# Rotation terms summed by VectorE in the PSUM bank, and four weighed steps of 32 in unsplit fp32

## The chip, the cores and the metric

The kernel runs on one core of one Trainium2 chip. The metric is the device time of one execution, in microseconds (us). One execution was also taken by the profiler. Its engines are TensorE (PE, with weight loads shown apart as PEld), VectorE (DVE), ScalarE (ACT), GpSimd (POOL) and SyncE (SP).

## The reference

Two transformer-like layers in fp32 over 2048 x 128 activations; the change touches the attention of the first. Cut to what matters there, with the sizes of the kernel (16 heads of 64, 2048 tokens, 64 latent channels):

```python
h = (x - mu) * rsqrt(var + eps) * ln_scale + ln_bias
c_q, c_kv = h @ w_down_q.T, h @ w_down_kv.T
q, k, v = heads(c_q @ w_up_q.T), heads(c_kv @ w_up_k.T), heads(c_kv @ w_up_v.T)
q, k = rope(q), rope(k)            # e*cos - o*sin, e*sin + o*cos
scores = q @ k.T / sqrt(64)
attn = softmax(scores)
out = merge(attn @ v) @ w_out.T + x
```

## The kernel before

`latents` makes the latent vectors and loads the weights. `heads` then works through 16 heads. A head has 4 groups of 512 queries (g), a group 8 steps, a step two key tiles of 128: 32 steps a head, 512 in all (`ALL`). The work of a step n is, engine by engine:

- TensorE: `score(n, i)` for the two tiles, two fp16 matmuls of 512 columns each (L558, L559), with the keys split in a high and a low part; then `weigh(n - 4, i)`, the sum of values weighted by the probabilities of four steps before (`LAG`). There each of the 4 query tiles takes three fp16 matmuls: high probabilities with high values (L577), high with low (L579), low with high (L581); 24 in a step. The 65th column of the values is one and gives the softmax's sum.
- ScalarE: `exponentials(n)` reads each score bank twice, once into fp16 `probs_hi` (L406) and once into fp32 `probs` (L407).
- GpSimd: `low_half(n)` subtracts the two into fp16 `probs_lo` (L372), 128x1024 a step.

Between these, a plan (`aux_units`) sets smaller units into the steps, each in one of three PSUM banks `aux` (`AUX`), filled by TensorE (`fill`) and emptied by VectorE (`empty`) in the same order; `aux_full` and `aux_free` count them. In a head:

- "rope", 8 rotations (4 of keys for the next head, in steps 0, 3, 7 and 10; 4 of queries, in steps 4, 12, 20 and 28). Each has two units, the projection and the swapped projection (L506, L507). VectorE multiplies one by the cosine and the other by the sine into `rope_term` (L433). GpSimd adds the two terms into `roped` (`rope_add`, L358). ScalarE copies that to fp16 (`high_halves`, L393, L394), and GpSimd subtracts the copy for the low half (`rope_low`, L366).
- "max", 64 tiles of plain scores (L522), of which VectorE takes row maxima (L447), two in a step and ahead of the group that uses them.
- "shift", once a group, in steps 4, 12, 20 and 28: VectorE reduces the partial maxima (`negated_maxima`, L462), TensorE waits for that (`shift_ready`) and turns the result (L527), VectorE copies it into the query operand (L450).
- "v", twice a head, in steps 17 and 19: values of the next head, copied to fp16 (L441) and their low part (L443).
- "norm", "turn" and "out", once a group: VectorE divides by the sum (L470, L472); for odd heads TensorE transposes (L532) and multiplies by the output weights in fp32 (L539).

Each engine works its instructions in the order of this plan. In step 4 of each group's eight, VectorE has in its queue: normalise, maxima, query cosine, query sine, `negated_maxima`, shift. Four lines of the plan say where they fall:

```python
    return -25 if g == 0 else KPAIR * g - 20
            plan += [(KPAIR * g - 12.5 + n / 2, "max", (g, n)) for n in range(NCH * QT)]
            plan += [(KPAIR * g - 3.5, "shift", g), (end, "norm", g)]
        plan += [(STEPS * h - 15 + 2 * i, "v", (h, i)) for i in range(2)]
```

Of the kernel before, what the change touches and what calls it, by code (L numbers as in the profile page):

```python
# [8 lines left out]
F32 = mybir.dt.float32  # L9
# [4 lines left out]
ALU = mybir.AluOpType  # L14
# [108 lines left out]
def latents(nc, dram, x, ident, keep):  # L123
    with ExitStack() as ctx:
# [19 lines left out]
        with nc.Block() as block:  # L144
# [32 lines left out]
            def _(dve):  # L177
                own = Order(dve, own_sem)
                for m in range(2):
                    dve.memset(keep["k_b"][m][LAT0:LAT0 + 1, :], 1.0)  # L180
                    dve.memset(keep["v"][m][:, :, DH0:DH0 + 1], 1.0)
                dve.wait_ge(x_in, 16)
# [76 lines left out]
VECTOR_STEPS = ()  # L259


def by_vector(n):

    return n % 16 in VECTOR_STEPS


def vector_tiles(n):

    return 2 * sum(by_vector(i) for i in range(n))


def pool_steps(n):

    return sum(not by_vector(i) for i in range(n))
# [36 lines left out]
def heads(nc, dram, x, keep):  # L311
    with ExitStack() as ctx:
# [5 lines left out]
        v = keep["v"]  # L318
        probs = sb("probs", [P, WIDE, 2, CH], F32)
        probs_hi = sb("probs_hi", [P, SLOTS, 2, CH], F16)  # L320
        probs_lo = sb("probs_lo", [P, SLOTS, 2, CH], F16)
        term = [[sb(f"rope_term{i}{j}", [P, CH], F32) for j in range(2)] for i in range(2)]
# [9 lines left out]
        (aux_full, aux_free, rope_sum, hi_ready, lo_ready, shift_ready, scores_ready, probs_ready, pool_low,  # L332
          vector_low, probs_used, inv_ready, norm_ready, v_own) = (
            sem(n) for n in ("aux_full", "aux_free", "rope_sum", "hi_ready", "lo_ready", "shift_ready",
                             "scores_ready", "probs_ready", "pool_low", "vector_low", "probs_used",
                             "inv_ready", "norm_ready", "v_own"))
# [6 lines left out]
        rope_no = {r: n for n, r in enumerate(ropes)}  # L343

# [5 lines left out]
        with nc.Block() as block:  # L350
            @block.gpsimd
            def _(pool):
                def rope_add(r):
                    kind, h, c = ropes[r]
                    pool.wait_ge(aux_free, unit_no["rope", (kind, h, c, 1)] + 1)
                    if r >= ROPED:
                        pool.wait_ge(lo_ready, r - ROPED + 1)
                    pool.tensor_tensor(roped[r % ROPED][:], term[r % 2][0][:], term[r % 2][1][:], ALU.add  # L358
                                       ).then_inc(rope_sum, 1)

# [8 lines left out]
                def low_half(n):  # L369
                    slot, wide = n % SLOTS, pool_steps(n) % WIDE  # L370
                    pool.wait_ge(probs_ready, 2 * n + 2)
                    pool.tensor_tensor(probs_lo[:, slot], probs[:, wide], probs_hi[:, slot], ALU.subtract  # L372
                                       ).then_inc(pool_low, 1)

                work = [(math.floor(rope_at(*rope)) + 1.5, "add", r) for r, rope in enumerate(ropes)]
                work += [(math.floor(rope_at(*rope)) + 3.5, "rope_low", r) for r, rope in enumerate(ropes)]
                work += [(n + 1, "low", n) for n in range(ALL) if not by_vector(n)]
                for _, kind, n in sorted(work):
                    if kind == "add":
                        rope_add(n)  # L380
                    elif kind == "rope_low":
                        rope_low(n)
                    else:
                        low_half(n)

            @block.scalar
            def _(act):
                def high_halves(r):
                    kind, h, c = ropes[r]
                    a, b, cols = chunk(kind, h, c)  # L390
                    act.wait_ge(rope_sum, r + 1)
# [4 lines left out]
                def exponentials(n):  # L396
                    slot, wide = n % SLOTS, pool_steps(n) % WIDE
                    if n >= SLOTS:
                        act.wait_ge(probs_used, n - SLOTS + 1)
                    if not by_vector(n) and pool_steps(n) >= WIDE:  # L400
                        act.wait_ge(pool_low, pool_steps(n) - WIDE + 1)
                    for i in range(2):
# [4 lines left out]
                        act.activation(bank if by_vector(n) else probs[:, wide, i], bank, ACT.Exp,  # L407
# [4 lines left out]
                for _, kind, n in sorted(work):  # L412
                    if kind == "exp":
# [5 lines left out]
            def _(dve):  # L419
                def empty(kind, arg):  # L420
# [6 lines left out]
                    if kind == "rope":  # L427
                        of, h, c, part = arg
                        r = rope_no[of, h, c]
                        if r >= 2:  # L430
                            dve.wait_ge(rope_sum, r - 1)
# [1479 lines left out]
```

## Time and profile before

| | us |
|---|---|
| median of 3 runs (lowest to highest) | 2524.74 (2518.95 to 2532.47) |
| the profiled execution | 2521.56 |
| its span, first to last instruction | 2519.8 |

Busy time over the span, in us: PE 2161.3 (86%), PEld 1281.7 (51%), DVE 1761.0 (70%), ACT 1747.7 (69%), POOL 1992.6 (79%). The heads take the stretch from about 60 to 1456 us of the span; the rest is the latents before them and the other three layers behind.

Busy time is what the records cover. Matmuls are pipelined and drawn to a modelled end, so a record is longer than the distance to the next one's start; idle time that is shown before a record counts from the end of the last. The chain of work that ended last covers only the last few per cent of this span, so it is not used. PEclk is the clock granted to TensorE as a share of 2.4 GHz.

### The profile page before, as it was taken

How to read it: one execution, taken by the hardware profiler on the slowest of the kernel's cores; microseconds unless marked ns; L12 is line 12 of the kernel's file. 1: busy time of each engine (PE TensorE's matmuls, PEld its weight loads, DVE VectorE, ACT ScalarE, POOL GpSimd, SP SyncE). 2: the span in 40 equal slices, each digit the busy share in tenths (PEclk: the TensorE clock that was granted, in tenths of full speed). 3: DMA queues.
4: the chain of work that ended last, by engine and by line, in shares of the span. 5: the costliest groups of instructions: out<-in, count | busy, mean ns of one | idle time of the engine just before them, and what ended most of it. 6: DMA issues, size and time to landing. Idle time of an engine off the chain costs nothing. (4 is left out here: it accounts for less than half of the span.)

```text
span 2519.8 us, 57597 instructions
## 1 busy us (share of the span) xinstructions
PE 2161.3 (86%) x22908; PEld 1281.7 (51%) x22908; DVE 1761.0 (70%) x3370; ACT 1747.7 (69%) x3518; POOL 1992.6 (79%) x1374
## 2 busy tenths in 40 slices
PE   2899999999999999999999969883888898888877
PEld 1355556556556555565565646541344444444444
DVE  7877777777777777777777459968777666666314
ACT  1588888888878878888888826552567665765552
POOL 3799999999999999999999916505777777776600
PEclk9899999999999999999999959985599988987889
DMA  3000000000000000000000001011111111111101
GB/s 137 1 2 2 2 2 2 2 2 2 2 2 2 2 2 2 2 2 2 2 2 2 2 13 27 26 36 33 39 26 27 27 27 26 26 27 24 26 3 38
DMA packets 37189, 39.58 MB, mean 16 GB/s; under 512 B 16240, under 2 KB 25664, under 8 KB 36160
## 3 DMA queue, kind: packets, MB, share of 16 engines
q0 software_dynamic: 16384, 16.81, 3.3%
q1 hardware_dynamic: 20544, 19.15, 2.4%
q8 instruction: 180, 2.95, 0.5%
q14 instruction: 81, 0.66, 0.1%
HBM read 34.35 MB, written 1.57 MB: 14 GB/s over the span
## 5 line engine op out<-in xcount | busy, mean ns | idle before, releaser
L372 POOL TENSOR_TENSOR probs_lo<-probs,probs_hi 128x1024 f16<-128x1024 f32 x512 | 1080.9, 2139 | 6.4 <-ACT probs L407 6.2
L447 DVE TENSOR_REDUCE part_max<-aux 128x1 f32<-128x512 f32 x1024 | 697.5, 689 | 244.0 <-PE aux L522 241.6
L406 ACT ACTIVATE probs_hi<-scores 128x512 f16<-128x512 f32 x1024 | 623.5, 609 | 163.3 <-PE scores L559 130.8
L1344 POOL DMA_INDIRECT far<-key_table,placeT x512 | 507.5, 991 | 255.6 <-issue 154.7
L407 ACT ACTIVATE probs<-scores 128x512 f32<-128x512 f32 x1024 | 628.9, 614 | 0.0
L577 PE MATMUL acc<-v,probs_hi 128*128 128x65 f16 x4096 | 451.0, 193 | 2.1 <-POOL probs_lo L372 2.1
L579 PE MATMUL acc<-v,probs_hi 128*128 128x64 f16 x4096 | 452.4, 195 | 0.0
L581 PE MATMUL acc<-v,probs_lo 128*128 128x65 f16 x4096 | 450.7, 193 | 0.0
L558 PE MATMUL scores<-q_a,k_a 128*128 128x512 f16 x1024 | 391.5, 382 | 53.2 <-ACT probs L407 53.1
L577 PEld LDWEIGHTS acc<-v,probs_hi 128*128 128x128 f16 x4096 | 384.7, 97 | 75.6 <-POOL probs_lo L372 2.4
L579 PEld LDWEIGHTS acc<-v,probs_hi 128*128 128x128 f16 x4096 | 381.6, 97 | 76.3 <-issue 1.1
L522 PE MATMUL aux<-k_a,q_a 128*128 128x512 f16 x1024 | 393.2, 385 | 4.7 <-ACT k_a L394 2.1
L559 PE MATMUL scores<-q_b,k_b 65*128 65x512 f16 x1024 | 391.6, 382 | 0.0
L581 PEld LDWEIGHTS acc<-v,probs_lo 128*128 128x128 f16 x4096 | 382.9, 99 | 0.0
L1363 ACT ACTIVATE farT<-a_turn 64x512 f32<-64x512 f32 x128 | 75.7, 591 | 166.2 <-PE a_turn L1525 165.9
L358 POOL TENSOR_TENSOR roped<-rope_term 128x512 f32<-128x512 f32 x128 | 163.2, 1275 | 26.7 <-DVE rope_term L433 26.7
L558 PEld LDWEIGHTS scores<-q_a,k_a 128*128 128x128 f16 x1024 | 100.3, 98 | 156.3 <-ACT probs L407 105.7
L559 PEld LDWEIGHTS scores<-q_b,k_b 65*128 65x128 f16 x1024 | 100.6, 98 | 107.5 <-issue 2.9
L522 PEld LDWEIGHTS aux<-k_a,q_a 128*128 128x128 f16 x1024 | 100.4, 98 | 83.4 <-DVE part_max L447 9.5
L802 POOL TENSOR_TENSOR e_hid_lo<-e_hid,e_hid_hi 128x512 f16<-128x512 f32 x64 | 74.2, 1160 | 63.3 <-ACT e_hid_hi L758 63.0
L1525 PE MATMUL a_turn<-ident,far 128*64 128x128 f32 x512 | 91.0, 307 | 32.7 <-DVE far L997 28.3
L1459 DVE SCALAR_TENSOR_TENSOR index<-relu,idx_w,index 128x512 f32<-128x512 f32 (+5 forms) x120 | 77.0, 642 | 53.9 <-ACT relu L1384 50.4
(280 smaller groups left out, 4000.6 us busy)
## 6 DMA issues: line engine op xcount, KB each, us to landing
far<-key_table,placeT POOLq DMA_INDIRECT x512, 2.4
e_w<-in_e_w SPq DMA_DIRECT2D x48, 64.0 KB, 1.9
w_stage<-in_wq SPq DMA_DIRECT2D x1, 1024.0 KB, 5.2
w_stage<-in_wq_sw SPq DMA_DIRECT2D x1, 1024.0 KB, 7.2
w_stage<-in_wk SPq DMA_DIRECT2D x1, 1024.0 KB, 5.0
w_stage<-in_wk_sw SPq DMA_DIRECT2D x1, 1024.0 KB, 5.0
cos<-in_cos SPq DMA_DIRECT2D x1, 1024.0 KB, 5.7
sin<-in_sin SPq DMA_DIRECT2D x1, 1024.0 KB, 7.7
```

Of the source, the lines that this page charges most:

```text
L358: pool.tensor_tensor(roped[r % ROPED][:], term[r % 2][0][:], term[r % 2][1][:], ALU.add).then_inc(rope_sum, 1)
L372: pool.tensor_tensor(probs_lo[:, slot], probs[:, wide], probs_hi[:, slot], ALU.subtract).then_inc(pool_low, 1)
L406: act.activation(probs_hi[:, slot, i], bank, ACT.Exp, scale=float(DH0) ** -0.5)
L407: act.activation(bank if by_vector(n) else probs[:, wide, i], bank, ACT.Exp, scale=float(DH0) ** -0.5).then_inc(probs_ready, 1)
L447: dve.tensor_reduce(part_max[g % 2][:, n % QT, n // QT:n // QT + 1], bank, AX.X, ALU.max).then_inc(aux_free, 1)
L522: ins = pe.matmul(bank, qa[g % QRING][:, t * P:(t + 1) * P], ka[h % 2][:, c * CH:(c + 1) * CH], start=True, stop=True)
L558: pe.matmul(out, ka[h % 2][:, keys], qa[g % QRING][:], start=True, stop=False)
L559: pe.matmul(out, kb[h % 2][:, keys], qb[g % QRING][:], start=False, stop=True).then_inc(scores_ready, 1)
L577: pe.matmul(out, probs_hi[:, n % SLOTS, i, queries], high, start=(kt == 0 and t == 0), stop=False, skip_group_check=True)
L579: pe.matmul(out[:, 0:DH0], probs_hi[:, n % SLOTS, i, queries], low, start=False, stop=False, skip_group_check=True)
L581: ins = pe.matmul(out, probs_lo[:, n % SLOTS, i, queries], high, start=False, stop=(kt == KT0 - 1), skip_group_check=True)
L1344: pool.indirect_dma_start(far[m][:, i, :], None, keep["table"], bass.IndirectOffsetOnAxis(ap=placeT[t % PLACES][:, i:i + 1], axis=0)).then ...
```

## The change

It does two things, both within the heads.

First, the rotation. The cosine product still goes to `term` in SBUF. The sine product is written back into its own PSUM bank, and VectorE itself adds `term` to it into `roped`, waiting for its own product (`rope_turned`) and for the low half of the rotation four before (`lo_ready`). GpSimd's `rope_add` is gone, and ScalarE's `high_halves` waits for VectorE. The bank comes free with the sum, not with the product.

Second, in steps 5, 13, 21 and 29 of each head (`WHOLE_STEPS`) there is one exponential a tile, in fp32, into `probs_whole` (a ring of 2), no low half, and `weigh` makes one fp32 matmul of 65 columns for each query tile in place of three fp16 ones: 8 in the step. They take the values from a further fp32 copy, `v_whole`, that VectorE writes at each "v" unit. Code for steps split by VectorE, of which there were none, is dropped.

```diff
+WHOLES = 2
+WHOLE_STEPS = (5, 13, 21, 29)
...
-        term = [[sb(f"rope_term{i}{j}", [P, CH], F32) for j in range(2)] for i in range(2)]
+        term = [sb(f"rope_term{i}", [P, CH], F32) for i in range(2)]
...
-                def rope_add(r):
-                    kind, h, c = ropes[r]
-                    pool.wait_ge(aux_free, unit_no["rope", (kind, h, c, 1)] + 1)
-                    if r >= ROPED:
-                        pool.wait_ge(lo_ready, r - ROPED + 1)
-                    pool.tensor_tensor(roped[r % ROPED][:], term[r % 2][0][:], term[r % 2][1][:], ALU.add
-                                       ).then_inc(rope_sum, 1)
...
-                work = [(math.floor(rope_at(*rope)) + 1.5, "add", r) for r, rope in enumerate(ropes)]
-                work += [(math.floor(rope_at(*rope)) + 3.5, "rope_low", r) for r, rope in enumerate(ropes)]
-                work += [(n + 1, "low", n) for n in range(ALL) if not by_vector(n)]
+                work = [(math.floor(rope_at(*rope)) + 3.5, "rope", r) for r, rope in enumerate(ropes)]
+                work += [(n + 1, "low", n) for n in range(ALL) if not whole(n)]
...
-                    act.wait_ge(rope_sum, r + 1)
+                    act.wait_ge(aux_free, unit_no["rope", (kind, h, c, 1)] + 1)
...
+                def whole_exponentials(n):
+                    m = whole_steps(n)
+                    if m >= WHOLES:
+                        act.wait_ge(probs_used, wholes[m - WHOLES] + 1)
+                    for i in range(2):
+                        tile = 2 * n + i
+                        act.wait_ge(scores_ready, tile + 1)
+                        act.activation(probs_whole[:, m % WHOLES, i], scores[tile % SCORES][:], ACT.Exp,
                                        scale=float(DH0) ** -0.5).then_inc(probs_ready, 1)
...
-                        table = keep["sin"] if part else keep["cos"]
-                        dve.tensor_tensor(term[r % 2][part][:], bank, table[:, c * CH:(c + 1) * CH], ALU.mult
-                                          ).then_inc(aux_free, 1)
+                        cols = slice(c * CH, (c + 1) * CH)
+                        if part == 0:
+                            dve.tensor_tensor(term[r % 2][:], bank, keep["cos"][:, cols], ALU.mult
+                                              ).then_inc(aux_free, 1)
+                        else:
+                            dve.tensor_tensor(bank, bank, keep["sin"][:, cols], ALU.mult).then_inc(rope_turned, 1)
+                            if r >= ROPED:
+                                dve.wait_ge(lo_ready, r - ROPED + 1)
+                            dve.wait_ge(aux_free, unit_no["rope", (of, h, c, 0)] + 1)
+                            dve.wait_ge(rope_turned, r + 1)
+                            dve.tensor_tensor(roped[r % ROPED][:], bank, term[r % 2][:], ALU.add
+                                              ).then_inc(aux_free, 1)
...
+                        dve.tensor_copy(v_whole[h % 2][:, tiles, 0:DH0], rows)
                         dve.tensor_copy(v[h % 2][:, tiles, 0:DH0], rows).then_inc(v_own, 1)
...
+                        if whole(n):
+                            ins = pe.matmul(out, probs_whole[:, m, i, queries], v_whole[h % 2][:, kt, :], start=first,
+                                            stop=last, skip_group_check=True)
+                            continue
```

VectorE's queue from the second "v" unit of a head to the shift, steps 19 and 20, with the semaphores that each instruction waits for, before:

```order
L441 CAST v<-aux 128x8x64 [waits probs_used,aux_full]
L443 TENSOR_TENSOR v<-aux,v 128x8x64 [waits v_own]
L447 TENSOR_REDUCE part_max<-aux 128x1 [waits aux_full]
L470 RECIPROCAL inv<-acc 128x4 [waits probs_used]
L472 TENSOR_TENSOR heads_out<-acc,inv 128x4x64 [waits inv_ready]
L447 TENSOR_REDUCE part_max<-aux 128x1 [waits aux_full]
L433 TENSOR_TENSOR rope_term<-aux,cos 128x512 [waits rope_sum,aux_full]
L433 TENSOR_TENSOR rope_term<-aux,sin 128x512 [waits rope_sum,aux_full]
L462 TENSOR_REDUCE shift<-part_max 128x4 [waits aux_free]
L450 CAST q_b<-aux 1x512 [waits aux_full]
```

and now:

```order
L453 COPY v_whole<-aux 128x8x64 [waits probs_used,aux_full]
L454 CAST v<-aux 128x8x64
L456 TENSOR_TENSOR v<-aux,v 128x8x64 [waits v_own]
L460 TENSOR_REDUCE part_max<-aux 128x1 [waits aux_full]
L483 RECIPROCAL inv<-acc 128x4 [waits probs_used]
L485 TENSOR_TENSOR heads_out<-acc,inv 128x4x64 [waits inv_ready]
L460 TENSOR_REDUCE part_max<-aux 128x1 [waits aux_full]
L437 TENSOR_TENSOR rope_term<-aux,cos 128x512 [waits aux_full]
L440 TENSOR_TENSOR aux<-aux,sin 128x512 [waits aux_full]
L445 TENSOR_TENSOR roped<-aux,rope_term 128x512 [waits rope_turned,aux_free,lo_ready]
L475 TENSOR_REDUCE shift<-part_max 128x4 [waits aux_free]
L463 CAST q_b<-aux 1x512 [waits aux_full]
```

The copy of the values stands ahead of the old one, the sine product goes to its bank, and the sum stands between it and the reduction to the shift.

TensorE's queue in one plain step before, from its scores to the start of the first weighed tile (three rows a query tile, eight times in the step):

```order
L558 MATMUL scores<-q_a,k_a 128x512
L559 MATMUL scores<-q_b,k_b 128x512
L558 MATMUL scores<-q_a,k_a 128x512
L559 MATMUL scores<-q_b,k_b 128x512
L522 MATMUL aux<-k_a,q_a 128x512
L577 MATMUL acc<-v,probs_hi 128x65
L579 MATMUL acc<-v,probs_hi 128x64
L581 MATMUL acc<-v,probs_lo 128x65
```

and now a step that weighs an unsplit one, entire:

```order
L557 MATMUL scores<-q_a,k_a 128x512
L558 MATMUL scores<-q_b,k_b 128x512
L557 MATMUL scores<-q_a,k_a 128x512
L558 MATMUL scores<-q_b,k_b 128x512
L525 MATMUL aux<-k_a,q_a 128x512
L579 MATMUL acc<-v_whole,probs_whole 128x65 x8
L525 MATMUL aux<-k_a,q_a 128x512
```

The 24 fp16 matmuls have become 8 in fp32; nothing else in the step has moved.

## Rows read from the trace of the kernel before

**Rows 1.** Busy time by stretch: head 6, head 7, one plain step (busy us (count) by engine; PEclk; DMA).
```profile
604.80:687.94 83.14, 77.28 (x1053) 48.33 (x1052) 62.87 (x103) 69.74 (x139) 83.14 (x48) 1.00 0.01 2
687.94:776.44 88.50, 81.67 (x1077) 51.77 (x1076) 64.97 (x106) 72.35 (x143) 88.07 (x51) 0.98 0.01 2
762.92:764.96 2.04, 2.04 (x31) 1.32 (x30) 1.38 (x2) 2.04 (x5) 2.04 (x2) 1.00 0.00 0
```

**Rows 2.** Timeline of GpSimd: start us, us, engine, line, operation, count.
```profile
760.05 10.49 POOL L372 TENSOR_TENSOR probs_lo<-probs,probs_hi 128x1024 f16<-128x1024 f32 x5
```

**Rows 3.** Groups by line, 70 to 1640 us, GpSimd: count | busy us, mean ns | idle.
```profile
L358 POOL TENSOR_TENSOR roped<-rope_term 128x512 f32<-128x512 f32 x125 | 159.4, 1275 | 6.5 <-DVE rope_term L433 6.5
...
L366 POOL TENSOR_TENSOR k_a<-roped,k_a 64x512 f16<-64x512 f32 x64 | 74.5, 1165 | 0.0
```

**Rows 4.** List of waits, 90 to 1448 us: us in total, times, longest.
```profile
ACT k_b L393 <- POOL roped L358: 57.6, 44, 2.3
...
PE scores L558 <- ACT probs L407: 53.1, 78, 2.6
...
PE aux L527 <- DVE shift L462: 48.1, 62, 1.3
...
ACT probs_hi L406 <- POOL probs_lo L372: 13.1, 14, 1.1
```

**Rows 5.** Timeline of VectorE, head 7, step 28: query rotation, shift.
```profile
767.51 0.68 DVE L433 TENSOR_TENSOR rope_term<-aux,sin 128x512 f32<-128x512 f32 x1
...
768.11 0.16 DVE L462 TENSOR_REDUCE shift<-part_max 128x4 f16<-128x16 f32 x1
```

**Rows 6.** Timeline of TensorE in the same step.
```profile
767.07 0.38 PE L507 MATMUL aux<-cq,wq_sw 128*128 128x512 f16 x1
...
767.28 0.19 PE L577 MATMUL acc<-v,probs_hi 128*128 128x65 f16 x1
...
767.62 0.19 PE L581 MATMUL acc<-v,probs_lo 128*128 128x65 f16 x1
...
768.42 0.38 PE L527 MATMUL aux<-ident,shift 128*1 128x128 f16 x4 [0.60 <-DVE shift L462]
```

**Rows 7.** Timeline of TensorE: an output product, the gate's fp32 matmuls.
```profile
795.08 0.38 PE L559 MATMUL scores<-q_b,k_b 65*128 65x512 f16 x1
...
795.30 1.05 PE L539 MATMUL aux<-w_out,headsT 128*128 128x128 f32 x8
...
1467.63 1.74 PE L906 MATMUL e_bank<-wg,e_xnT 128*128 128x16 f32 x14 [0.69 <-ACT e_xnT L737]
```

**Rows 8.** Timeline of VectorE, head 7, steps 19 and 20: values to shift.
```profile
744.19 0.69 DVE L441 CAST v<-aux 128x512 f16<-128x512 f32 x1
...
744.92 0.69 DVE L443 TENSOR_TENSOR v<-aux,v 128x512 f16<-128x512 f32 x1
...
745.53 0.68 DVE L447 TENSOR_REDUCE part_max<-aux 128x1 f32<-128x512 f32 x1
...
748.47 0.16 DVE L462 TENSOR_REDUCE shift<-part_max 128x4 f16<-128x16 f32 x1
```

**Rows 9.** Timeline of VectorE ahead of the first scores.
```profile
63.02 0.69 DVE L433 TENSOR_TENSOR rope_term<-aux,cos 128x512 f32<-128x512 f32 x1 [1.03 <-PE aux L507]
...
65.78 0.69 DVE L433 TENSOR_TENSOR rope_term<-aux,cos 128x512 f32<-128x512 f32 x1 [0.27 <-POOL roped L358]
...
74.83 9.65 DVE L447 TENSOR_REDUCE part_max<-aux 128x1 f32<-128x512 f32 x16
```

**Rows 10.** List of waits, 1440 to 1452 us.
```profile
PE acc L577 <- POOL probs_lo L372: 2.1, 2, 1.2
```

**Rows 11.** Timeline of TensorE, head 7, step 11: its longest wait.
```profile
720.74 0.39 PE L558 MATMUL scores<-q_a,k_a 128*128 128x512 f16 x1 [2.54 <-ACT probs L407]
```

**Rows 12.** Stretches behind that wait in head 7 and head 5; clock follows POOL.
```profile
722.60:725.60 3.00, 3.00 (x12) 1.09 (x10) 1.90 (x4) 2.85 (x7) 3.00 (x3) 0.50 0.00 0
550.80:553.80 3.00, 2.99 (x37) 1.67 (x33) 2.71 (x7) 3.00 (x7) 3.00 (x3) 1.00 0.00 0
```

More of the change, by code:

```diff
@@ L181, in _ @@
                     dve.memset(keep["v"][m][:, :, DH0:DH0 + 1], 1.0)
+                    dve.memset(keep["v_whole"][m][:, :, DH0:DH0 + 1], 1.0)
                 dve.wait_ge(x_in, 16)
@@ L258, with whole, whole_steps, split_steps @@
 QRING = 4
[L259 to L274, printed above, removed]
+WHOLES = 2
+WHOLE_STEPS = (5, 13, 21, 29)
+def whole(n):
+    return n % STEPS in WHOLE_STEPS
+def whole_steps(n):
+    return sum(whole(i) for i in range(n))
+def split_steps(n):
+    return sum(not whole(i) for i in range(n))
 def rope_at(kind, h, c):
@@ L343, in heads @@
         rope_no = {r: n for n, r in enumerate(ropes)}
+        wholes = [n for n in range(ALL) if whole(n)]
         def chunk(kind, h, c):
@@ L412, in _ @@
                 for _, kind, n in sorted(work):
-                    if kind == "exp":
+                    if kind == "exp" and whole(n):
+                        whole_exponentials(n)
+                    elif kind == "exp":
                         exponentials(n)
@@ L474, in normalise @@
                                       ).then_inc(norm_ready, 1)
[L476 to L488 removed]
+                dve.wait_ge(keep["rope_in"], 2 * 16)
+                for _, kind, arg in units:
+                    if kind == "norm":
                         normalise(arg)
@@ L549, in score @@
                     if tile >= SCORES:
[L550 to L554 removed]
+                        pe.wait_ge(probs_ready, tile - SCORES + 1)
                     key = 2 * (n % KPAIR) + i
@@ L576, in weigh @@
                         out = acc[g % 2][:, t * (DH0 + 1):(t + 1) * (DH0 + 1)]
-                        pe.matmul(out, probs_hi[:, n % SLOTS, i, queries], high, start=(kt == 0 and t == 0), stop=False,
+                        first, last = kt == 0 and t == 0, kt == KT0 - 1
+                        if whole(n):
+                            ins = pe.matmul(out, probs_whole[:, m, i, queries], v_whole[h % 2][:, kt, :], start=first,
+                                            stop=last, skip_group_check=True)
+                            continue
+                        pe.matmul(out, probs_hi[:, n % SLOTS, i, queries], high, start=first, stop=False,
                                   skip_group_check=True)
@@ L580, in weigh @@
                                   skip_group_check=True)
-                        ins = pe.matmul(out, probs_lo[:, n % SLOTS, i, queries], high, start=False,
-                                        stop=(kt == KT0 - 1), skip_group_check=True)
+                        ins = pe.matmul(out, probs_lo[:, n % SLOTS, i, queries], high, start=False, stop=last,
+                                        skip_group_check=True)
                     if i:
@@ L618, in layer0_attention @@
         keep["v"] = [sb(f"v{i}", [P, KT0, VW], F16) for i in range(2)]
+        keep["v_whole"] = [sb(f"v_whole{i}", [P, KT0, DH0 + 1], F32) for i in range(2)]
         for n in ("rope_in", "head_w_in"):
```

54 lines of the change are left out of this document (18 added, 36 removed).

## Prediction

> **What bounds the kernel now.** The change touches only the stage of the 16 heads, and there I read first the busy time in two neighbouring heads [rows 1]: head 6 takes 83.1 us and head 7 88.5 us, 85.8 on average, and GpSimd is busy in 171.2 of the 171.6 us. Neither TensorE (77.3 and 81.7) nor VectorE (62.9 and 65.0) nor ScalarE (69.7 and 72.4) comes near. So GpSimd looks like the bound. Its load agrees: five low halves in a row take 10.49 us, the last of them 2.13, so one follows another every 2.09 us; 32 of these, 8 rotation sums at about 1.22 and 8 rotation low halves at about 1.12 (durations of 1275 and 1165 ns, less the 0.05 by which records overlap) are 66.9 + 9.8 + 9.0 = 85.7 us a head [rows 2, 3].
>
> The second reading is how far below lies the next bound, since that is all that a lighter GpSimd can give. TensorE's busy share does not tell, as its records overlap. A plain step (two score tiles, two maxima tiles, one weighed step, no rotation) takes 2.04 us from its first score matmul to that of the next, with TensorE never idle [rows 1]. A head is 32 of these, 65.3 us; 16 rotation tiles of two matmuls at 0.216, 6.9; the values, 32 matmuls at 0.03, 0.9; four shifts of four matmuls at 0.055, 0.9; and, on average of odd and even heads, two turns of four transposes at 0.109 and two products of eight records at 0.111, 2.7. That is 76.7 us of issue.
>
> TensorE then waits at two places, seen in the list of waits [rows 4]. At score matmuls it waits for the exponentials 53.1 us in 78 times, and 0.16 us more each time, because a 512-column record is drawn 0.38 long while the next could start after 0.22 [rows 7]: 66 us over the stage, 4.1 a head. ScalarE is late there because GpSimd is: it waits 57.6 us for the summed rotation and 13.1 for a low half. **These waits are GpSimd's doing.** At the shift it waits for VectorE 48.1 us in 62 times, again plus 0.16: 3.8 a head. That wait is not GpSimd's doing. Before the shift of a group VectorE must finish the maxima, the normalisation and both rotation products that stand ahead of it in its queue [rows 5]: the sine product starts at 767.51, the reduction to the shift at 768.11, and TensorE, whose last matmul began at 767.62, goes on at 768.42 [rows 6]. Beyond its 76.7 of issue and these 3.8 the head takes another 5.3 us. I take 4.4 of them as GpSimd's, between the 4.1 that rows show and the 5.3. So the head free of GpSimd costs 85.8 - 4.4 = 81.4 us, no more than that below today's.
>
> **The change, part by part.**
> 1. GpSimd loses 8 sums and 4 low halves a head: 9.8 + 8.4 = 18.2 us, from 85.7 to 67.5. It stops being the bound. Worth 4.4 us a head, the waits named above, and no more.
> 2. Four weighed steps of 32 use unsplit fp32. They remove 24 fp16 matmuls and put 8 fp32 ones in. The 12 fp16 matmuls of a tile start between 767.28 and 767.62, 0.031 apart [rows 6], 0.73 us a step. An fp32 matmul is two records: the four of one output product are eight records in 1.05 us, the last drawn 0.275, so 0.111 apart [rows 7]. These stream 128 columns, and the new ones 65, so the question is whether streaming or loading the 128 weight columns sets the 0.111. The gate's fp32 matmuls stream only 16 columns against the same 128x128 weights, and 14 of them take 1.74 us with the last 0.26, 0.11 apart too [rows 7]. Between 16 and 128 columns nothing changes, so 65 columns cost 0.111 a record as well: 16 x 0.111 = 1.78 us a step, 1.05 more than now, **+4.2 us a head**. The ends are 0.054 a record (the 0.216 of 512 fp16 columns scaled to two passes of 65) and 0.165 (load and stream one after the other). I take 0.111, since two rows on either side of 65 columns give it. The Trainium skill, "TensorE: Matmul & The Clock Gate", section "Weight-path perf modes", says that the fast weight load is on for 128 weights only where the type isn't FP32; that speaks against this change, and the rows agree (fp16 weights every 0.031, fp32 every 0.111).
> 3. VectorE sums the rotation. Product and sum depend on each other; of such a pair (the copy of the values and the subtraction behind it) the second starts 0.73 after the first, where independent ones start 0.60 apart [rows 8]. So each sum adds 0.73: 5.8 us a head, of an engine with 20 to spare. But four of the eight, those of the queries, stand right between the sine product and the reduction to the shift, with TensorE waiting: **4 x 0.73 = 2.9 us a head** on the path. No row has a VectorE product written back to PSUM. The near rows read PSUM and write SBUF in 0.69; I take 0.69 and allow 0.8, which adds 0.4 a head. The key rotation of step 3 also leaves its sum in VectorE's queue when step 4 begins: sine product to about 0.9 us, normalisation, maxima and query rotation behind it back to back, so the shift comes 0.7 later again, **+0.7 a head**. Key rotations of steps 0, 7 and 10 have plain steps behind them, where VectorE has 0.7 to spare in each; they cost nothing while that stands, 0.7 each otherwise.
> 4. The extra fp32 copy of the values: two a head at 0.60. That of step 17 has time to drain. That of step 19 does not: from the values at 744.19 VectorE works without a pause to the shift at 748.47 [rows 8], so everything is **0.6 later, once a head**.
> 5. ScalarE loses 8 exponentials of a head. It was late only where GpSimd was, so nothing is gained beyond part 1.
>
> Sum for a head: 85.8 - 4.4 + 4.2 + 2.9 + 0.7 + 0.6 = 89.8 us, 4.0 more. For 15 heads +60. Ahead of the first score VectorE is busy almost without a gap from 63.02 to 91 us [rows 9], with seven query and key rotations and both value tiles in it: 7 x 0.73 + 2 x 0.6 = 6.3, less the 0.5 in which it waits for GpSimd's sums, +5.8. The last head has one rotation left and ends by GpSimd now, TensorE waiting 2.1 us for the last low halves [rows 10]: it loses those and, taken as about as much, its waits for exponentials, 4 in all, and pays 4.2 and 0.7, +1.
>
> The clock: after the longest wait of TensorE, 2.54 us before a score matmul [rows 11], the granted clock is at 0.50 (1.2 GHz) for some 3 us in head 7, and not in head 5 behind the same wait [rows 12]; 3 us at half pace cost some 1.5. That wait goes. The new shift waits of steps 4 and 20 are 0.77 + 0.73 + 0.7 = 2.2 and 1.5 + 0.73 + 0.6 = 2.8 us, about as long (the 1.5: step 20 begins at 744.58 and holds 2.7 us of issue, so TensorE is ready at 747.3 and goes on at 748.8, 0.3 after the reduction [rows 8]), so such falls may come at either. I put in +6 for all heads (a fall in about one head of four more than now), with 0 and +45 (both waits of every head) as ends.
>
> Together 60 + 5.8 + 1 + 6 = +73 us. The profiled execution took 2521.6 us, its span 2519.8; with the sum it becomes 2595. The median of the runs is 3.2 above it, so **2597 us** is the forecast, 2.9% slower. A difference under 0.5%, 13 us, can't be told from none here.
>
> **The rivals.**
> - GpSimd's relief wins. Streaming sets the pace of fp32 matmuls at 65 columns (0.054 a record, a whole step costs 0.15 more), and VectorE's sums fit in time that TensorE loses anyway. Then a head is 81.4 + 0.6 = 82.0, 3.8 less; 15 of these save 57, the start costs 5.8: 2474. It needs both; the 16-column row speaks against the first, the uninterrupted VectorE rows against the second. Chance 0.05.
> - Only one of the two holds: cheap fp32 with the full waits gives 85.8 - 4.4 + 0.6 + 4.2 = 86.2 a head, with the start and the last head +13, 2538; full fp32 with hidden sums 85.8 - 4.4 + 4.2 = 85.6, with the start 2528. Relief and price cancel. Chance 0.10, most of it within 0.5%. The Trainium skill, "FP8 and Floating Point Precision", section "TensorE Precision Notes", counts four passes for true FP32 and no more; by that alone a step would take 8 x 4 passes at the 0.031 of an fp16 one, an estimate of 1.0 us, +1.1 a head, and the time would be 2545.
> - The longer shift waits cost the clock in both places of nearly every head: +45 instead of +6, 2636. For it: the half clock does follow a wait of 2.5 us; against: behind that same wait it also stays away [rows 12], and one of the new ones is shorter. Chance 0.18.
> - Weight loads of fp32 don't overlap the stream: 16 x 0.165 = 2.64 a step, 3.4 more a head than forecast, 2650. Both rows of [rows 7] speak against it. Chance 0.05.
> - The waits for exponentials stay, because ScalarE (1.9 of the 2.04 us of a plain step) is late behind its rotation copies by itself: up to 4.4 a head more, 2663. Chance 0.05. The plain steps behind rotations now run at 2.04, against it.
>
> **How the numbers follow.** The forecast has 0.57. Its own range is 2565 (no clock loss, parts of the queue delays hidden) to 2620. To hold 8 in 10 it is stretched over most of the clock rival: 2560 to 2645. Faster by over 0.5%: 0.05. Within 0.5%: 0.07. Slower: 0.88.
>
> **What would show it.** GpSimd falls from 99% to below 80% busy in a head; the waits of score matmuls for exponentials nearly vanish; the 8 fp32 weighing matmuls appear as 16 records 0.111 apart; the waits at the shift double, from 0.94 to about 1.9 on average; a head takes near 90 us, odd and even 2.7 apart or more. Wrong would be: fp32 records closer than 0.1, shift waits unchanged, or score matmuls that still wait for ScalarE.

## The result, and the profile after

| | us |
|---|---|
| after, median of 8 runs (lowest to highest) | 2622.84 (2618.16 to 2630.79) |
| before, median of 8 runs | 2523.89 (2518.95 to 2532.47) |
| ratio after to before | 1.0393, 95% interval 1.0374 to 1.0411 |
| the profiled execution; its span | 2620.57; 2618.8 |

The changed kernel is 3.9% slower, +99 us, inside the range (2560 to 2645) and on the side that was forecast; the forecast itself, +73, was a quarter too small.

Heads 6 and 7, busy time by stretch, as in [rows 1]:

```profile
643.94:735.54 91.60, 83.84 (x1021) 54.92 (x1020) 69.19 (x113) 66.33 (x131) 66.92 (x37) 0.96 0.01 2
735.54:828.26 92.72, 84.98 (x1045) 56.91 (x1044) 70.76 (x116) 68.29 (x135) 68.70 (x38) 0.98 0.01 2
```

GpSimd has fallen from 83.1 and 88.1 us busy to 66.9 and 68.7. TensorE and VectorE have both gone up, and the two heads together take 184.3 us instead of 171.6. The stage as a whole, from the first score matmul to the first of the last head (15 heads), before and after:

```profile
90.50:1374.00 1283.50, 1184.78 (x15841) 744.50 (x15840) 955.16 (x1556) 1062.99 (x2098) 1278.44 (x717) 0.99 0.01 2
```

```profile
96.50:1472.80 1376.30, 1259.82 (x15369) 830.60 (x15368) 1046.98 (x1706) 1008.01 (x1978) 1012.99 (x538) 0.97 0.01 2
```

That is +92.8 us of the 99. The first score comes at 96.5 us instead of 90.5, +6.0, and all that follows the start of the last head takes 1146 us in both. The waits in the heads, to be read against [rows 4]:

```profile
PE aux L530 <- DVE shift L475: 113.1, 63, 2.3
...
PE aux L509 <- DVE v L456: 6.7, 15, 0.4
...
PE scores L557 <- ACT probs L400: 0.6, 2, 0.4
```

The waits of score matmuls are gone, 53.1 to 0.6. Those at the shift have grown from 48.1 to 113.1. A new one has come at the first rotation tile of step 20, 6.7 in 15 waits. The timeline of VectorE in step 4 of head 7 shows how, and that of TensorE where it ends:

```profile
746.63 0.70 DVE L440 TENSOR_TENSOR aux<-aux,sin 128x512 f32<-128x512 f32 x1
747.46 0.69 DVE L445 TENSOR_TENSOR roped<-aux,rope_term 128x512 f32<-128x512 f32 x1
748.07 0.17 DVE L483 RECIPROCAL inv<-acc 128x4 f32<-128x4 f32 x1
...
749.81 0.69 DVE L440 TENSOR_TENSOR aux<-aux,sin 128x512 f32<-128x512 f32 x1
750.64 0.69 DVE L445 TENSOR_TENSOR roped<-aux,rope_term 128x512 f32<-128x512 f32 x1
751.25 0.16 DVE L475 TENSOR_REDUCE shift<-part_max 128x4 f16<-128x16 f32 x1
```

```profile
751.55 0.38 PE L530 MATMUL aux<-ident,shift 128*1 128x128 f16 x4 [2.27 <-DVE shift L475]
```

The key rotation of step 3 ends in a sum (747.46) ahead of the normalisation, the query's sum (750.64) stands between sine product and reduction, and TensorE goes on at 751.55 after 2.27 us idle. Where [rows 5] have 0.60 between the sine product and the reduction, here it is 1.44.

Step 20, the same two engines, with the fp32 copy (792.76) ahead of the old one:

```profile
792.76 0.69 DVE L453 COPY v_whole<-aux 128x512 f32<-128x512 f32 x1
793.37 0.68 DVE L454 CAST v<-aux 128x512 f16<-128x512 f32 x1
794.08 0.69 DVE L456 TENSOR_TENSOR v<-aux,v 128x512 f16<-128x512 f32 x1
...
798.46 0.16 DVE L475 TENSOR_REDUCE shift<-part_max 128x4 f16<-128x16 f32 x1
```

```profile
794.83 0.39 PE L509 MATMUL aux<-cq,wq 128*128 128x512 f16 x1 [0.44 <-DVE v L456]
...
796.41 0.19 PE L586 MATMUL acc<-v,probs_lo 128*128 128x65 f16 x1
798.77 0.38 PE L530 MATMUL aux<-ident,shift 128*1 128x128 f16 x4 [2.16 <-DVE shift L475]
```

VectorE works from 792.76 to 798.46 without a pause, 5.70 us where [rows 8] have 4.28. The fp32 price stands in TensorE's timeline of a step that weighs an unsplit one:

```profile
739.32 0.38 PE L525 MATMUL aux<-k_a,q_a 128*128 128x512 f16 x1
739.54 1.89 PE L579 MATMUL acc<-v_whole,probs_whole 128*128 128x65 f32 x16
741.27 0.38 PE L525 MATMUL aux<-k_a,q_a 128*128 128x512 f16 x1
```

Sixteen records between 739.54 and 741.27, 1.73 us, against 0.73 for the 24 that they replace. Last, the granted clock (the third figure from the end of a row) in two stretches right behind the wait of step 4:

```profile
751.55:752.50 0.95, 0.95 (x7) 0.51 (x8) 0.53 (x1) 0.00 (x0) 0.21 (x1) 1.00 0.09 17
752.60:755.60 3.00, 3.00 (x30) 1.89 (x29) 1.54 (x4) 2.18 (x4) 0.56 (x1) 0.54 0.00 0
```

It goes down to half (1.2 GHz) from 752.8 to 756.2 us. Between the first and the last score the trace has 21 such stretches of 3.4 us, before it had 6. Each of the 21 begins within 1.4 us after a wait at the shift of step 4 or 20: all 14 waits of 2.27 us are followed by one and 7 of the 15 of 2.16; none follows the 1.44 us waits of steps 12 and 28.

### The profile page after: what moved, and what is told of

Read it like the earlier page. It is cut to its first block and busy times, and to the rows that moved or that the text cites. A ratio compares the mean times of both kernels' runs of the same rounds, so it can differ in the third digit from the quotient of the medians.

```text
span 2618.8 us, 56165 instructions
## 1 busy us (share of the span) xinstructions
PE 2241.3 (86%) x22396; PEld 1370.5 (52%) x22396; DVE 1859.6 (71%) x3532; ACT 1689.2 (65%) x3390; POOL 1710.2 (65%) x1182
## 5 line engine op out<-in xcount | busy, mean ns | idle before, releaser
L368 POOL TENSOR_TENSOR probs_lo<-probs,probs_hi 128x1024 f16<-128x1024 f32 x448 | 945.5, 2129 | 326.3 <-ACT probs L400 325.3
L399 ACT ACTIVATE probs_hi<-scores 128x512 f16<-128x512 f32 x896 | 550.7, 615 | 194.0 <-PE scores L558 184.4
L400 ACT ACTIVATE probs<-scores 128x512 f32<-128x512 f32 x896 | 555.9, 620 | 0.0
L584 PE MATMUL acc<-v,probs_hi 128*128 128x64 f16 x3584 | 404.2, 197 | 0.0
L582 PE MATMUL acc<-v,probs_hi 128*128 128x65 f16 x3584 | 403.5, 195 | 0.0
L586 PE MATMUL acc<-v,probs_lo 128*128 128x65 f16 x3584 | 402.7, 194 | 0.0
L582 PEld LDWEIGHTS acc<-v,probs_hi 128*128 128x128 f16 x3584 | 341.7, 98 | 68.0 <-issue 5.4
L584 PEld LDWEIGHTS acc<-v,probs_hi 128*128 128x128 f16 x3584 | 339.0, 98 | 71.7 <-issue 5.8
L410 ACT ACTIVATE probs_whole<-scores 128x512 f32<-128x512 f32 x128 | 71.3, 599 | 187.8 <-PE scores L558 187.8
L579 PEld LDWEIGHTS acc<-v_whole,probs_whole 128*128 128x128 f32 x1024 | 125.4, 192 | 9.4
L579 PE MATMUL acc<-v_whole,probs_whole 128*128 128x65 f32 x1024 | 124.1, 272 | 0.0
L530 PE MATMUL aux<-ident,shift 128*1 128x128 f16 x256 | 24.5, 217 | 113.1 <-DVE shift L475 113.1
```

The costliest lines, as they stand in the source:

```text
L399: act.activation(probs_hi[:, slot, i], bank, ACT.Exp, scale=float(DH0) ** -0.5)
L400: act.activation(probs[:, wide, i], bank, ACT.Exp, scale=float(DH0) ** -0.5).then_inc(probs_ready, 1)
L579: ins = pe.matmul(out, probs_whole[:, m, i, queries], v_whole[h % 2][:, kt, :], start=first, stop=last, skip_group_check=True)
L582: pe.matmul(out, probs_hi[:, n % SLOTS, i, queries], high, start=first, stop=False, skip_group_check=True)
L584: pe.matmul(out[:, 0:DH0], probs_hi[:, n % SLOTS, i, queries], low, start=False, stop=False, skip_group_check=True)
L586: ins = pe.matmul(out, probs_lo[:, n % SLOTS, i, queries], high, start=False, stop=last, skip_group_check=True)
```

## The experiments

The figure that compares them best is the time of 15 heads, from the first score matmul to the first of the last head: 1283.5 us before, 1376.3 after. Whole-kernel ratios are to the kernel before, run beside them. The code behind the heads is the same in all, but from the last score matmul to the end the kept traces take 1070 to 1091 us; so a whole-kernel time can lie some 10 us beside what the heads say.

### The sum alone

Only the rotation part; `WHOLE_STEPS` empty and no fp32 values.

```diff
-WHOLE_STEPS = (5, 13, 21, 29)
+WHOLE_STEPS = ()
...
-                        dve.tensor_copy(v_whole[h % 2][:, tiles, 0:DH0], rows)
```

> Only the rotation's sum on VectorE; every step splits its probabilities, no fp32 copy of the values. My theory (TensorE sets the pace, its wait at the shift grows by the sum): a head 81.4 free of GpSimd + 5 x 0.8 for the sums on the path = 85.5 us, plus up to 0.9 where the longer wait of step 4 (about 2.4 us) costs the clock; start +5, end -3: 2521 to 2537 us, no change to speak of. Rival (the sum is hidden, GpSimd's relief is what counts): GpSimd needs 76, TensorE 81.4 a head, about 2465 us.

Measured: 2547.53 us, ratio 1.0079 (1.0048 to 1.0109). Its waits, and the stretch of 15 heads:

```profile
PE aux L528 <- DVE shift L473: 113.2, 63, 2.5
...
PE scores L555 <- ACT probs L399: 0.8, 4, 0.3
```

```profile
95.50:1402.00 1306.50, 1196.57 (x15842) 761.66 (x15841) 1028.28 (x1676) 1055.36 (x2098) 1136.61 (x598) 0.97 0.01 2
```

1306.5 us, 1.5 a head more than before, where I had expected -0.3 to +0.6; 2547.5 lies above my 2537. The waits are those of the changed kernel, 113.2 at the shift (113.1 there) and nearly none for exponentials, and GpSimd has 13% to spare. So the rival falls: the sum is not hidden, it takes back all that GpSimd's relief gives. The clock can account for the excess, though no run takes it away here: it is granted at 0.97 on average as in the changed kernel, with 18 stretches at half, and there is no fp32 matmul in any weighed step. So the fp32 of the weighed steps is not needed to bring the clock down.

### The unsplit steps alone

Four unsplit steps, with the sum on GpSimd as before (`rope_add` back in its queue, both products to SBUF).

```diff
+                    pool.tensor_tensor(roped[r % ROPED][:], term[r % 2][0][:], term[r % 2][1][:], ALU.add
+                                       ).then_inc(rope_turned, 1)
...
-                            dve.tensor_tensor(bank, bank, keep["sin"][:, cols], ALU.mult).then_inc(rope_turned, 1)
+                        dve.tensor_tensor(term[r % 2][part][:], bank, table[:, c * CH:(c + 1) * CH], ALU.mult
+                                          ).then_inc(aux_free, 1)
```

> Only the four unsplit steps; GpSimd sums the rotation as before. My theory (16 fp32 records at 0.111 us in place of 24 fp16 ones at 0.030): GpSimd needs 77 a head, TensorE 81.4 + 4.3 + 0.6 for the copy of the values = 86.3 against 85.8 now; with the start 2525 to 2540 us. Rival (fp32 is cheap, the whole loss of the change lies in the sum): 81.4 + 0.6 + 0.6 = 82.6 a head, 2478 us.

Measured: 2520.86 us, ratio 0.9971 (0.9951 to 0.9990). Waits and stretch:

```profile
PE aux L534 <- DVE shift L479: 48.3, 62, 1.3
...
PE scores L561 <- ACT probs L411: 2.0, 4, 1.1
```

```profile
91.80:1371.60 1279.80, 1224.21 (x15370) 811.40 (x15369) 969.49 (x1586) 1005.97 (x1978) 1157.81 (x658) 1.00 0.01 2
```

The waits for exponentials are gone here as well, those at the shift are as before (48.3 against 48.1), the clock is at 1.00, and the 15 heads take 1279.8, 3.7 less than before. Four unsplit steps alone give back what they take. The expectation, 2525 to 2540, was slightly high, and the rival's 2478 is far off: the relief pays for fp32, and leaves next to nothing. **The two halves cost +0.8% and -0.3% alone and +3.9% together**, since either of them brings the whole relief and it can be had once. In the 15 heads they cost +23.0 and -3.7 us alone and +92.8 together, 73.5 more than their sum; the waits for exponentials, the relief that was counted twice, are some 63 us of that (51.8 in that stretch before, and 0.16 for each of 72 fewer). The falls of the clock, 18 and 0 alone and 21 together, differ as well and are not separated here.

### The reduction to the shift ahead of the rotation

```diff
-                    if kind == "shift":
-                        negated_maxima(arg)
...
+                        if n == NCH * QT - 1:
+                            negated_maxima(g)
```

> The changed kernel with the reduction to the shift moved from behind the query rotation to right behind the last maxima tile. My theory: the waits at the shift (8.0 us a head) and the falls of the clock behind them (about 1.8) go, a bank wait of about 1 us may stay in steps 4 and 20: a head 81.5 to 82.5, 2465 to 2480 us, faster than before. Rival (the loss is the price of fp32 and TensorE can't use the time): no more than 2% under the changed kernel, 2570 us or more.

Measured: 2499.51 us, ratio 0.9897 (0.9860 to 0.9935). Stretch, and TensorE's waits that are left:

```profile
96.20:1351.30 1255.10, 1235.37 (x15370) 808.47 (x15369) 1033.18 (x1706) 1006.24 (x1978) 1012.97 (x538) 1.00 0.01 2
```

```profile
PE aux L509 <- DVE v L454: 6.7, 15, 0.4
PE aux L525 <- DVE rope_term L435: 6.3, 29, 0.2
PE aux L525 <- DVE roped L443: 6.2, 32, 0.6
```

1255.1 us, 121 less than the changed kernel, from moving one 0.16 us reduction a few places up in VectorE's queue. The 113.1 us at the shift have left the list, and the clock is 1.00. The rival (nothing under 2570) falls. My 2465 to 2480 was too low by some 20 us: a head takes 83.7 us where I had 81.5 to 82.5. Waits of 0.2 us for the rotation's banks come in place of the long ones, 12.5 us of them in this list and 0.16 more for each of 61, 1.4 a head where I had allowed about 1. What makes up the rest of the miss is not shown.

### The same move in the kernel before

Sum on GpSimd, no unsplit steps; in VectorE's code the reduction leaves its place at the shift:

```diff
-                    if kind == "shift":
-                        negated_maxima(arg)
...
+                        if n == NCH * QT - 1:
+                            negated_maxima(g)
```

> The kernel before with that same move. My theory: GpSimd's 85.7 us a head hold it, so taking away 3.8 us a head of TensorE's waits gives almost nothing: 2510 to 2525 us. Rival (TensorE's waits at the shift set the time before as well): 3.8 x 15 less, 2467 us.

Measured: 2524.45 us, ratio 0.9998 (0.9976 to 1.0020).

```profile
90.40:1370.00 1279.60, 1194.44 (x15842) 744.42 (x15841) 954.42 (x1556) 1066.69 (x2097) 1276.86 (x717) 0.99 0.01 2
```

```profile
PE scores L558 <- ACT probs L407: 84.2, 99, 2.6
```

GpSimd is busy in 1276.9 of 1279.6 us. The waits at the shift are gone, and those of score matmuls for exponentials have grown from 53.1 to 84.2: TensorE arrives sooner and waits for GpSimd instead. So in the kernel before, GpSimd is the bound, as the first reading of the prediction said, and the shift wait costs nothing there. It begins to cost when GpSimd is relieved. Its trace has 10 stretches at half clock, against 6, each at one of the 15 waits for exponentials of 2.4 to 2.6 us; they need no wait at the shift.

### Work for TensorE in the waits

Six matmuls of 512 columns before each wait at the shift; they write the bank that the shift's matmuls then overwrite.

```diff
                     elif kind == "shift":
+                        for _ in range(6):
+                            pe.matmul(bank, keep["wq"][:, 0:P], keep["cq1"][:, 0:CH], start=True, stop=True)
                         pe.wait_ge(shift_ready, arg + 1)
```

> The changed kernel with six more fp16 matmuls of 512 columns (1.3 us, results overwritten) in TensorE's queue before each wait at the shift; the shortest of these waits is 1.6 us, so they end before it does. My theory (the part of the loss that I had under-sized is the half clock behind these waits, about 1.8 us a head): the falls of the clock vanish, the shift comes no earlier, a head 90.3 instead of 92.2, about 2595 us. Rival (the clock costs nothing that matters, the loss lies in longer waits): 2620 us or more, as six matmuls a group can only add.

Measured: 2591.00 us, ratio 1.0228 (1.0164 to 1.0292).

```profile
96.10:1431.70 1335.60, 1306.47 (x15730) 838.75 (x15729) 1046.85 (x1706) 1006.03 (x1979) 1013.35 (x538) 1.00 0.01 2
```

With 384 more matmuls the kernel is faster than the changed one by 32 us. In the 15 heads it is 40.7 us less, the clock is 1.00 on average and no stretch at half is left; VectorE's busy time is the same within 0.2 us. The rival, 2620 or more, falls. So the half clock behind the waits cost the changed kernel 32 to 41 us, some 2 us for each of the 21. The figure of the heads, 41, is the better one: from the last score matmul to the end this trace takes 1087 us and that of the changed kernel 1075.

### The sum, and the early reduction, without unsplit steps

The edits of the sum alone and of the early reduction in one kernel:

```diff
-WHOLE_STEPS = (5, 13, 21, 29)
+WHOLE_STEPS = ()
...
-                    if kind == "shift":
-                        negated_maxima(arg)
...
+                        if n == NCH * QT - 1:
+                            negated_maxima(g)
```

> The sum on VectorE and the early reduction to the shift, every step split. My theory: no wait at the shift and no fp32, TensorE 76.1 of issue + 0.4 + about 1 of bank waits = 77.5, GpSimd 76: a head 77.5 to 78.5, start +5: 2400 to 2420 us, the fastest of these. Rival (relieving GpSimd by the unsplit steps is needed as well): GpSimd holds it above 80 a head, 2440 us or more, slower than the changed kernel with the early reduction.

Measured: 2432.64 us, ratio 0.9613 (0.9553 to 0.9672).

```profile
95.40:1283.00 1187.60, 1174.45 (x15842) 743.77 (x15841) 1014.74 (x1676) 1056.83 (x2098) 1135.19 (x598) 1.00 0.01 2
```

```profile
POOL probs_lo L367 <- ACT probs L399: 54.2, 72, 5.3
...
PE scores L555 <- ACT probs L399: 0.8, 4, 0.2
```

1187.6 us for 15 heads, 79.2 each, 95.9 less than before and 67.5 less than with the unsplit steps beside it. Of these 67.5, 9.1 are the wait for the values behind the fp32 copy (6.7 in 15 waits, and 0.16 for each), which only the other kernel has. That leaves 58.4 for 60 unsplit steps, 1.0 us each, as TensorE's timeline has it (1.73 less 0.73). GpSimd is busy 96% and TensorE waits 0.8 us for exponentials. The relief by the sum alone is enough; the rival, under which GpSimd would still hold it, falls. The median is 13 us over the upper end of what I expected, and a head 0.7 over; the same small bank waits (12.2 us and 0.16 for each of 60, 1.4 a head where about 1 was allowed) are the larger part of that.

### Eight unsplit steps

```diff
-WHOLE_STEPS = (5, 13, 21, 29)
+WHOLE_STEPS = (1, 5, 9, 13, 17, 21, 25, 29)
```

> The changed kernel with eight unsplit steps of 32 (1, 5, 9, ...) instead of four. My theory (1.05 us a step more, all on TensorE's path): +4.3 a head, +69: 2680 to 2700 us. Rival (what costs is the mix, a switch between fp16 and fp32 or the copy of the values, not the fp32 matmuls): under 2650 us. Cheap fp32: 2630 us.

Measured: 2671.26 us, ratio 1.0546 (1.0481 to 1.0610).

```profile
96.80:1516.30 1419.50, 1303.13 (x14890) 887.36 (x14889) 1049.72 (x1706) 949.14 (x1858) 888.59 (x478) 0.98 0.01 2
```

43.2 us more than the changed kernel in 15 heads for 60 more unsplit steps, where 1.0 us each makes 60. It is between my figure and the first rival's bound of 2650. The row shows one reason: the clock is 0.98 instead of 0.97. The trace has 7 stretches at half instead of 21, but they are not all of one length; one of them lasts over 10 us:

```profile
207.20:217.40 10.20, 10.20 (x55) 6.76 (x54) 3.56 (x6) 4.98 (x10) 3.05 (x2) 0.50 0.01 2
```

In all they last 41 us, those of the changed kernel 72. By the experiment above (40.7 us lost in these 72) the 31 fewer are worth some 17, and 43 + 17 = 60 is 1.0 a step. So the price of fp32 holds; this run by itself doesn't settle it, since the clock moved with it, but the previous experiment, in which the clock is 1.00 on both sides, gives the same 1.0.

### The unsplit steps and the early reduction, sum on GpSimd

The kernel of the unsplit steps alone, with the reduction moved in the same way:

```diff
-                    if kind == "shift":
-                        negated_maxima(arg)
...
+                        if n == NCH * QT - 1:
+                            negated_maxima(g)
```

> The unsplit steps and the early reduction, the rotation summed by GpSimd as before. My theory: TensorE 76.1 + 4.3 + 0.5 = 81, GpSimd 77.3: 81 to 82 a head, 2455 to 2470 us. Rival (GpSimd's late sums hold the first half of each head even so): 83 to 84, 2490 us.

Measured: 2480.41 us, ratio 0.9787 (0.9724 to 0.9851).

```profile
90.90:1327.50 1236.60, 1223.24 (x15369) 808.98 (x15368) 967.57 (x1586) 1004.53 (x1978) 1156.68 (x658) 1.00 0.01 2
```

1236.6 us, 82.4 a head, is 0.4 above what my theory had for the heads (81 to 82) and below the rival's 83. The median lies 10 us above the range, halfway to the rival's 2490, but from the last score matmul to the end this trace takes 1091 us where that of the kernel before takes 1078. Beside the unsplit steps, then, the kernel with GpSimd's sum is the faster one: 1236.6 us against 1255.1 with the sum on VectorE, 2480.4 against 2499.5. The sum on VectorE is worth having only where it relieves the engine that holds the kernel.

### One wait less before the sum

```diff
-                            dve.wait_ge(aux_free, unit_no["rope", (of, h, c, 0)] + 1)
                             dve.wait_ge(rope_turned, r + 1)
```

> The changed kernel, the sum waiting for the sine product alone and not for the cosine product as well (which VectorE ended before it). The trace of the changed kernel has the sum 0.82 us behind the product it waits for, the subtraction of the values, with one wait, 0.71 to 0.73. My theory (the second wait is the 0.09 that my price of the sum lacked, five times a head on the path): 5 x 0.09 x 15 = 7 us less, 2610 to 2618 us. Rival (the 0.82 comes from writing the product to PSUM): no change, 2623.

Measured: 2619.25 us, ratio 1.0370 (1.0329 to 1.0410), against 1.0393 for the changed kernel: the intervals overlap, and 2619 lies just over my 2610 to 2618. The 15 heads take 1372.1 us, 4.2 less than in the changed kernel's trace, too little to tell from none by one trace of each. VectorE's timeline, sine product and sum of step 4:

```profile
748.63 0.69 DVE L440 TENSOR_TENSOR aux<-aux,sin 128x512 f32<-128x512 f32 x1
749.43 0.69 DVE L444 TENSOR_TENSOR roped<-aux,rope_term 128x512 f32<-128x512 f32 x1
```

The sum starts 0.80 behind its product instead of 0.83. But it still has two waits, not one as my expectation has it: the one for its product, and the one for the low half of the rotation four before (`lo_ready`). The first four rotations of the kernel don't have the latter. The same trace shows the fourth, with one wait, and right behind it the fifth, with two:

```profile
69.86 0.69 DVE L440 TENSOR_TENSOR aux<-aux,sin 128x512 f32<-128x512 f32 x1
70.58 0.69 DVE L444 TENSOR_TENSOR roped<-aux,rope_term 128x512 f32<-128x512 f32 x1
...
71.79 0.69 DVE L440 TENSOR_TENSOR aux<-aux,sin 128x512 f32<-128x512 f32 x1
72.59 0.69 DVE L444 TENSOR_TENSOR roped<-aux,rope_term 128x512 f32<-128x512 f32 x1
```

That is 0.72 with one wait, as in the first three, and 0.80 with two; the later rotations all lie between 0.79 and 0.81. In the changed kernel the fourth, with two waits, has 0.79 and the fifth, with three, 0.82. With one wait and the product in PSUM the pair costs what the pair of [rows 8] costs with one wait and the product in SBUF (0.73). So the whole 0.10 that my price lacked goes with the two further waits, though both had been met before, and the rival, by which it is the product in PSUM, falls.

### The fastest

The kernel with the sum and the early reduction, every step split, less the second wait:

```diff
-                            dve.wait_ge(aux_free, unit_no["rope", (of, h, c, 0)] + 1)
                             dve.wait_ge(rope_turned, r + 1)
```

> The sum on VectorE, the early reduction, every step split, and that one wait less. Off TensorE's waits the shorter sum should give little, at most the 0.09 in steps 4 and 20 where the rotation's bank is waited for: 2425 to 2433 us against 2433 with both waits. Rival (VectorE's length still sets the head): 8 x 0.09 x 15 = 11 us less, 2422.

Measured: 2428.47 us, ratio 0.9619 (0.9579 to 0.9659).

```profile
94.60:1279.70 1185.10, 1173.24 (x15842) 743.99 (x15841) 1015.44 (x1676) 1056.52 (x2098) 1135.61 (x598) 1.00 0.01 2
```

In the range expected. It is 3.8% faster than the kernel before and 7.4% faster than the changed one. Against the version with both waits (0.9613) no difference can be measured; the 15 heads take 2.5 us less.

## Why the prediction was right, and where it was short

**What bounds it.** Right. GpSimd held the kernel before (84.2 us of waits for exponentials once the shift's are taken away), and TensorE's own 81 us lay close beneath. The sentence that relief is worth 4.4 us a head and no more is borne out by 53.1 us of waits that turn into 0.6.

**The range.** 2560 to 2645 was a stretched one. The range of my forecast by itself, 2565 to 2620, ends 3 us below the 2622.8 that were measured; the result is inside only because I had widened it for the rival of the clock, and it was indeed the clock that was short.

**Part 2, the price of fp32.** Right: 16 records in 1.73 us against my 1.78, +1.0 a step, +4.0 a head instead of +4.2. The row with 16 columns had told what 65 would cost. The rule of the Trainium skill, "TensorE: Matmul & The Clock Gate", section "Weight-path perf modes", that fp32 weights don't load fast, agrees with this (0.108 a record, 0.030 for fp16). By the four passes that the Trainium skill counts in "FP8 and Floating Point Precision", section "TensorE Precision Notes", a step would have taken an estimated 1.0 us, and 1.73 was measured.

**Parts 3 and 4, the sum and the copy on the path.** Right in place and nearly in size. Steps 4, 12, 20 and 28 wait as foreseen. In the stretches of 15 heads the waits at the shift are 109.2 us against 46.9 (the lists above take in the last head too), 4.2 a head more, and 6.7 with 0.16 more for each of 15 waits is 0.6: 4.8 a head, where the terms 2.9, 0.7 and 0.6 make 4.2. The term that was small is "each sum adds 0.73"; it adds 0.84 (1.44 less 0.60), five times a head, +0.6, and what it lacked are the sum's second and third wait. Step 4 waits 2.27 us where I had 2.2. In step 20 it is 2.16 where I had 2.8, since TensorE has already lost 0.6 (0.44 and 0.16) at the first rotation tile, ahead of the shift.

**The start and the last head.** +6.0 against +5.8, and 0 against +1. The sum alone brings the first score 5.0 later, the unsplit steps alone 1.3.

**The clock is the term that failed in size.** The prediction put in "+6 for all heads (a fall in about one head of four more than now)". There were 21 falls instead of 6, and with TensorE kept at work in the waits the kernel is 32 us faster (41 in the heads). The kernel before had 6 of its own, some 12 us, so the change's share is 20 to 29 rather than 6. I had priced the wait and what follows it in the same paragraph, and had seen that a wait of this length brings a fall in one of two cases; but the new waits come twice in every head instead of once in two, and I discounted that to one fall in four heads with no row behind it. In the kernel before, 6 of the 8 waits of that kind in the 15 heads have a fall at or right behind them. A fall was also priced too low, at 1.5 us where the filled waits make it 1.9 (40.7 for 21). It was the rival "the longer shift waits cost the clock", with +45 and a chance of 0.18, that came nearest to this.

The account over 15 heads: 60 unsplit steps +60; waits at the shift +62 and at the values +9; waits of score matmuls -51 and 0.16 for each of 72 fewer, -63; clock +29. Together +97, where +92.8 was measured. The 4 or 5 too many may be half-clock time that passes inside other waits; that was not tried.

**The signs.** GpSimd's share in heads 6 and 7 is 74% (66.92 and 68.70 of 91.60 and 92.72), the waits for exponentials are gone, the records are 0.108 apart, and a wait at the shift is 1.8 on average, 1.96 with the 0.16, against about 1.9. One sign failed: odd and even heads were to lie 2.7 us apart or more, and heads 6 and 7 lie 1.1 apart. Head 6 has two falls of the clock in it and head 7 one (0.96 and 0.98).

**The arithmetic.** Two figures of the prediction don't come out of their own terms, neither by enough to matter: the 48.1 us at the shift make 3.6 a head over the 16 heads by which the waits for exponentials were divided, not 3.8, and the time by four passes comes to 2547, not 2545.

**What I had missed entirely** stands in no term: that the dear wait was not bound to the sum. The reduction to the shift needs only the maxima, which VectorE has long ended; it stands behind the rotation by the order of the plan. I took the queue's order as given and priced the sum in it, and so had the two parts as one bill. With the reduction moved ahead, the sum on VectorE is a gain of 3.9%, as long as GpSimd would otherwise hold the kernel. That also bounds "4.4 us a head and no more": it was true only while the wait at the shift stood. Between the two kernels with the early reduction and every step split, the heads take 1279.6 us with GpSimd's sum and 1187.6 with VectorE's, 6.1 a head.

## What to carry to other kernels

Before relieving a bound engine, add up what the next one needs, with its waits sorted by who causes them: only those that go back to the relieved engine come back, here 4.4 of 9 us a head, and two edits that each relieve it are paid twice and rewarded once. Work moved to an engine with time to spare is not free when it lands between an operand and someone who waits for it; look at what stands behind it in that queue, and whether it has to. And price a wait of some 2 us on TensorE with the half clock that may follow it.

## What the runs showed of the hardware that I had not expected

- Six more matmuls in each wait at the shift, 384 in all, made the kernel 32 us faster: the clock stayed at 1.00 through the heads instead of 0.97.
- Falls of the clock follow the same waits in some places and not in others: 113.1 to 113.4 us at the shift brought 21 stretches at half clock in the changed kernel (72 us in all), 18 with the sum alone (68 us), 7 with eight unsplit steps (41 us, one of them over 10).
- A VectorE sum that waits for the product before it, 128x512 in PSUM, starts 0.72 us behind it with that wait alone, 0.80 with one more and 0.82 to 0.83 with two more, though the others had been met before; independent operations of that size start 0.60 apart.
- fp32 matmuls of 65 columns cost 0.108 us a record, as those of 16 and of 128 columns do (0.111): at these widths the time of a record doesn't follow its columns. That it is the loading of the 128 weight columns that is paid fits this, but no run varied the weights.
